# Mamba stage of an audio tower: u x B and the scan of a state as two instructions of half the channels each

**Trace summary.** How to read it: one execution, slowest core, us unless ns; L and a number is a source line. 1 busy time by engine, 2 the same in 40 slices (tenths; PEclk the granted TensorE clock), 3 DMA queues, 4 the chain that set the end, 5 groups by cost and what they waited for, 6 DMA issues and landing times.

```text
span 3368.8 us, 37131 instructions
## 1 busy us (share of the span) xinstructions
PE 2901.0 (86%) x8904; PEld 1496.9 (44%) x8904; DVE 2715.1 (81%) x2808; ACT 1940.8 (58%) x3598; POOL 1999.1 (59%) x916
## 2 busy tenths in 40 slices
PE   4888658999999999999999999999999986888775
PEld 2566423443444334444434444443444433777654
DVE  3655649999999999999999999999999994445456
ACT  2545446667676767666676767676666763444322
POOL 0000008888888787878888887878788882000121
PEclk8877679999999999999999999999999997777688
DMA  9000003333333333333333333333333332000012
GB/s 278 0 0 0 27 26 79 79 80 78 93 72 90 73 84 76 95 81 78 80 79 94 70 91 72 84 85 87 83 77 82 80 80 98 4 7 6 7 40 67
DMA packets 130535, 232.61 MB, mean 69 GB/s; under 512 B 16931, under 2 KB 121368, under 8 KB 129763
## 3 DMA queue, kind: packets, MB, share of 16 engines
q10 hardware_dynamic: 105600, 180.95, 22.3%
q1 hardware_dynamic: 22038, 46.21, 4.4%
q0 software_dynamic: 2752, 4.04, 0.4%
HBM read 202.18 MB, written 29.46 MB: 69 GB/s over the span
## 4 chain that ended last, share of the span: by engine, by line
DVE 30%; PE 29%; POOL 15%; ACT 12%; issue 9%; DMA 3%; ACTq 1%; DVEq 1%; POOLq 0%; SPq 0%
DVE arena L2005 14%; POOL arena L1667 13%; DVE ps L1994 9%; PE ps L942 5%; DMA arena<-bc_rows 2%; PE ps L1102 2%; PE ps L906 2%; PE ps L1090 2%; ACT L1514 1%; POOL arena L1647 1%; ACT L1476 1%; PE ps L1173 1%; PE ps L787 1%; PE ps L779 1%; ACT arena L1380 1%
## 5 line engine op out<-in xcount | busy, mean ns | idle before, releaser
L1667 POOL TENSOR_TENSOR arena<-arena 128x968 f32<-128x968 f32 x640 | 1572.4, 2485 | 144.3 <-DVE arena L2005 134.7
L2005 DVE TENSOR_TENSOR_SCAN arena<-arena,ps 128x968 f32<-128x968 f32 x560 | 1215.0, 2170 | 80.0 <-POOL arena L1667 33.1
L942 PE MATMUL ps<-arena,ident 128*128 128x484 f32 x2560 | 1142.4, 571 | 43.1 <-POOL arena L1667 43.0
L1443 ACT ACTIVATE arena<-arena,nega 128x480 f32<-128x480 f32 x1280 | 809.1, 686 | 372.4 <-DVE arena L2005 146.8
L942 PEld LDWEIGHTS ps<-arena,ident 128*128 128x128 f32 x2560 | 477.9, 190 | 535.0 <-issue 459.0
L1994 DVE TENSOR_TENSOR ps<-arena,ps 128x968 f32<-128x968 f32 x560 | 654.8, 1169 | 36.1 <-PE ps L933 19.4
L898 PE MATMUL ps<-arena,wk 128*128 128x484 f32 x640 | 289.8, 575 | 5.8 <-ACT arena L1366 5.8
L1688 POOL DMA_INDIRECT s_rows<-arena x32 | 34.3, 1072 | 367.4 <-DVE arena L2182 360.1
L933 PE MATMUL ps<-arena,sel 128*128 128x484 bf16 x560 | 208.2, 372 | 50.7 <-DVE ps L1994 46.7
L1641 POOL TENSOR_TENSOR arena<-arena 128x484 f32<-128x484 f32 x40 | 44.3, 1108 | 315.3 <-ACT arena L1393 315.3
L1626 POOL PARTITION_ALL_REDUCE arena<-arena x1 | 0.4, 380 | 389.0 <-DVE arena L1930 389.0
(11 more groups left out here) (327 smaller groups left out, 4185.9 us busy)
## 6 DMA issues: line engine op xcount, KB each, us to landing
arena<-bc_rows ACTq DMA_DIRECT2D x720, 242.0 KB, 3.3
s_rows<-xs SPq DMA_DIRECT2D x1, 17424.0 KB, 48.5
arena<-w_dram SPq DMA_DIRECT2D x2, 2048.0 KB, 10.4
wp<-layers_dram SPq DMA_DIRECT2D x5, 518.0 KB, 3.7
wo<-layers_dram SPq DMA_DIRECT2D x5, 514.5 KB, 4.6
wk_rows<-arena SPq DMA_DIRECT2D x10, 256.0 KB, 2.0
wk<-wk_rows SPq DMA_DIRECT2D x5, 512.0 KB, 4.5
arena<-moe_rows_dram SPq DMA_DIRECT2D x1, 2560.0 KB, 18.3
```

The source lines that it names most:

```text
L942: mm = nc.tensor.matmul(bank(Y + i), ident[:], gq[:, n % DB, i, :], start=(n == 0), stop=False)
L1443: a = nc.scalar.activation(dA[:, n % DB, i, :].rearrange("p (b t) -> p b t", b=GB)[:, :, 1:T], dt[:, par, i, :].rearrange("p (b t) -> p b ...
L1667: nc.gpsimd.tensor_tensor(gq[:, n % DB, :, :], hs[:, n % DB, :, :], cb[:, n % DB:n % DB + 1, :].to_broadcast([P, 2, N]), ALU.mult)\
L2005: nc.vector.tensor_tensor_scan(hs[:, n % DB, :, :].rearrange("p i t -> p (i t)"), dA[:, n % DB, :, :].rearrange("p i t -> p (i t)"), pdb.r ...
```

**Starting point.**

| what | value |
|---|---|
| median time of three runs | 3376.67 us |
| profiled execution: its time, its span | 3370.6 us, 3368.8 us |
| PE (TensorE matmul) busy | 2901.0 us, 86% |
| DVE (VectorE) busy | 2715.1 us, 81% |
| POOL (GpSimd) busy | 1999.1 us, 59% |
| ACT (ScalarE) busy | 1940.8 us, 58% |
| granted TensorE clock, mean | 0.924 of full speed |
| chain that ended last | DVE 30%, PE 29%, POOL 15%, ACT 12%, issue 9% |

**Computes.**

```python
def _mamba(x, in_w, conv_w, conv_b, xproj_w, dtproj_w, dtproj_b, A_log, D_skip, out_w):
    ...
    dt = jax.nn.softplus(dtr @ dtproj_w.T + dtproj_b)
    A = -jnp.exp(A_log)
    dA = jnp.exp(dt[..., None] * A)
    dBx = dt[..., None] * Bs[:, :, None, :] * xc[..., None]

    def step(h, inp):
        dA_t, dBx_t, C_t = inp
        h = dA_t * h + dBx_t
        return (h, jnp.einsum('bds,bs->bd', h, C_t))
    ...
    y = jnp.swapaxes(ys, 0, 1) + D_skip * xc
    y = y * jax.nn.silu(z)
    return y @ out_w.T
```

**Modification.** The product u x B and the scan of a state, each one VectorE instruction over both halves of the channels before, become two, one for each half, in the order product 0, product 1, scan 0, scan 1. States 5 and 11, whose product comes from GpSimd, keep one scan over both halves. The first half's product waits for the first half of the scan of the state before it, the second half's for the second. The scan names the waits for dA and for the ring of `hs` ahead of the one for the product. Counters of the two semaphores run in halves; the other engines wait for both halves as before.

```diff
-        db = ps[:, DBP:DBP + 2, :].rearrange("p k n -> p (k n)")[:, 0:2 * N]
...
-        s_db = count("s_db", STATES - NP, credit=1)
+        s_db = count("s_db", 2 * (STATES - NP), credit=2)
...
-        s_h = count("s_h", STATES, credit=DB)
+        s_h = count("s_h", 2 * STATES, credit=2 * DB)
...
-                pe.wait_ge(s_db.sem, s_db.at(j + n // STATES, ORD[n % STATES]))
+                pe.wait_ge(s_db.sem, s_db.at(j + n // STATES, 2 * ORD[n % STATES]))
...
-                act.wait_ge(s_h.sem, s_h.at(j, n + 1 - DB))
+                act.wait_ge(s_h.sem, s_h.at(j, 2 * (n + 1 - DB)))
...
-                    pool.wait_ge(s_h.sem, s_h.at(j, n + 1))
+                    pool.wait_ge(s_h.sem, s_h.at(j, 2 * n + 2))
...
             def scan_db(j, par, n):
-                if n == 0:
-                    dve.wait_ge(p_u.sem, p_u.at(j))
-                dve.wait_ge(s_h.sem, s_h.at(j, n))
-                dve.wait_ge(s_b.sem, s_b.at(j, ORD[n] + 1))
-                nc.vector.tensor_tensor(db.rearrange("p (i t) -> p i t", i=2), u[:, par, :, :],
-                                        ps[:, BB:BB + 1, 0:N].to_broadcast([P, 2, N]), ALU.mult)\
-                    .then_inc(s_db.sem, 1)
+                for i in range(2):
+                    if n == 0 and i == 0:
+                        dve.wait_ge(p_u.sem, p_u.at(j))
+                    if i == 0:
+                        dve.wait_ge(s_b.sem, s_b.at(j, ORD[n] + 1))
+                    dve.wait_ge(s_h.sem, s_h.at(j, 2 * n - 1 + i))
+                    nc.vector.tensor_tensor(bank(DBP + i), u[:, par, i, :], bank(BB), ALU.mult).then_inc(s_db.sem, 1)
 
             def scan_h(j, n):
+                dve.wait_ge(s_da.sem, s_da.at(j, n + 1))
+                dve.wait_ge(s_gq.sem, s_gq.at(j, n + 1 - DB))
                 if n in PSET:
                     dve.wait_ge(s_pd.sem, s_pd.at(j, PSET.index(n) + 1))
+                    nc.vector.tensor_tensor_scan(hs[:, n % DB, :, :].rearrange("p i t -> p (i t)"),
+                                                 dA[:, n % DB, :, :].rearrange("p i t -> p (i t)"),
+                                                 pdb.rearrange("p i t -> p (i t)"),
+                                                 0.0, ALU.mult, ALU.add).then_inc(s_h.sem, 2)
                 else:
-                    dve.wait_ge(s_db.sem, s_db.at(j, ORD[n] + 1))
-                dve.wait_ge(s_da.sem, s_da.at(j, n + 1))
-                dve.wait_ge(s_gq.sem, s_gq.at(j, n + 1 - DB))
-                nc.vector.tensor_tensor_scan(hs[:, n % DB, :, :].rearrange("p i t -> p (i t)"),
-                                             dA[:, n % DB, :, :].rearrange("p i t -> p (i t)"),
-                                             pdb.rearrange("p i t -> p (i t)") if n in PSET else db,
-                                             0.0, ALU.mult, ALU.add).then_inc(s_h.sem, 1)
+                    for i in range(2):
+                        dve.wait_ge(s_db.sem, s_db.at(j, 2 * ORD[n] + 1 + i))
+                        nc.vector.tensor_tensor_scan(hs[:, n % DB, i, :], dA[:, n % DB, i, :], bank(DBP + i),
+                                                     0.0, ALU.mult, ALU.add).then_inc(s_h.sem, 1)
```

**Outcome.** New time over old: 0.995, so faster.

The changed kernel takes 3361.45 us (median of 9 runs, 3357.15 to 3369.2), the kernel before 3377.26 us beside it (9 runs, 3372.95 to 3392.67). The ratio is 0.995, with a 95% interval of 0.9934 to 0.9966: 16 us faster, where 75 us were forecast. The profiled execution of the changed kernel has a span of 3359.0 us against 3368.8 us. These are two lines of its page, the busy time of each engine and the chain that ended last.

What follows compares the result with a forecast made beforehand. VectorE's product and scan were taken to bound the Mamba rounds: 3.48 us a state falling to 3.28 us, 0.20 us over 560 states, 112 us, two thirds kept as 75 us, giving 3302 us, range 3245 to 3368.

Steps and rivals of the forecast that it cites:

- the pace of VectorE: Product and scan on VectorE after the change: products 1.10 us, half scans 2.09 us and some 0.09 us more, 3.28 us a state.
- the tails of dependent instructions and the 0.19 us gaps: Between VectorE's product and scan: dependent starts at 2.20 and 1.20 us, at times 0.19 us idle, all should be hidden.
- The way to be slower that it named: VectorE's halves are not overlapped and each costs its whole duration: 3.68 us a state, about 3450 us; slower had chance 0.09.
- The 3.48 us for a state before the change: VectorE's product, scan and idle time before them, 3.55 us, less 0.06 us of waiting for GpSimd.
- the 112 us: Whole gain on VectorE if all lies on the path: 0.20 us a state over 560 states.
- eight: Waits of the product and scan halves after the change, in place of five before.
- I take two thirds of the gain: 75 us: Share of the 112 us over the Mamba rounds expected to shorten the kernel, as not all lies on the path.
- should count whole: Last third of a round: the chain runs through product and scan, so VectorE's gain there counts in full.
- the chain of waits: Through product and scan in a round's last third; mostly GpSimd, ScalarE, TensorE and the load of C in the first two.
- nearly level: First two thirds of a round: GpSimd, ScalarE, TensorE and the load of C almost match VectorE, which will meet waits.
- GpSimd's, which the change doesn't touch: Idle time before VectorE's product and scan that waits for GpSimd: 15.2 / 243 = 0.06 us a state, left out of the gain.

**Why the prediction was right on VectorE's pace and wrong on the gain.**

The prediction was 3302 us, with 3245 to 3368 us as its range; 3361 us were measured. The time lies inside the range, but the gain was 16 us and not 75 us.

Right: the pace of VectorE. The prediction gave a state 3.28 us after the change, by two product halves of 0.55 us and two scan halves of about 1.09 us; it takes 3.25 us (the two products 1.12 to 1.14 us, the two scans 2.12 us). It said that the tails of dependent instructions and the 0.19 us gaps would be hidden; both are. The way to be slower that it named, halves that don't overlap and cost 3.68 us for a state, didn't come about.

Two slips in its sum are small. The 3.48 us for a state before the change hold (6.7 + 2.6) / 243 = 0.04 us of waits for TensorE and ScalarE, which the change can't hide any more than the wait for GpSimd that was taken off; without them the 112 us would have been some 21 us less. And a state has seven waits after the change, not eight.

Wrong: the step "I take two thirds of the gain: 75 us", and with it the claim that in the last third of a round the gain "should count whole". About one seventh of the 112 us was kept. The step rested on the chain of waits, which in the kernel before runs through product and scan late in the round. That chain says what ended last; it doesn't say how close the next limit is. The next limit was 0.40 us away in a round of 57.65 us. Late in the round, from the next input norm to the product of the gate, where the gain was to count whole, 0.23 us of a round came.

The main cause: a second limit stood 0.40 us behind VectorE's product and scan, at a round of 57.25 us. It is TensorE's program, which runs in order, together with GpSimd's product with C where a scan blocks it. TensorE was busy about 53.4 us of the 57.65 us of a round, and of its idle time only a small part waited for VectorE's product u x B: 11.5 us between 1000 and 2000 us, where 17.35 rounds lie, 0.66 us a round. The change brought that down to 4.3 us, by 0.41 us a round, and the round got shorter by 0.40 us. TensorE's other waits stayed or grew: for GpSimd's product with C 20.7 us instead of 19.1 us, for the product of the gate 22.2 us instead of 19.4 us. The rest of VectorE's gain came back as waits of its own: for the matmul that spreads B 25.9 us instead of 6.7 us, for the matmul ahead of the gate 10.4 us instead of 2.0 us.

Four things show that this is a limit and not a coincidence. Three quite different kernels end at the same round: the new order of waits alone (57.26 us, 3.41 us for a state), the split alone (57.26 us) and both together (57.25 us, 3.25 us for a state). With half of the convolution's matmuls left out, the kernel before keeps its round of 57.65 us, and the changed kernel goes from 57.25 to 56.62 us; in total the change was then worth 39 us instead of 16. With GpSimd's own product u x B halved in the changed kernel, nothing moved (57.25 us). And with the two scans that block GpSimd reading PSUM instead of SBUF, the changed kernel fell to 3325 us and its round to 56.15 to 56.26 us, with no wait for GpSimd's product left in VectorE or TensorE and TensorE's own work unchanged, while VectorE's waits for the matmul that spreads B rose from 25.9 to 41.3 us in 1000 us.

The half of the round from the MLP's norm to the next input norm (28.94 us before, 28.88 us after) has two limits, where the prediction saw engines "nearly level" and gave no number for them: TensorE's queue (0.81 us of VectorE's waits, new), and GpSimd's product with C, which takes 4.2 us instead of 2.3 us where it meets a scan with both inputs in SBUF, and then holds up VectorE by 0.99 us. A second such meeting lies between the product of the gate and the MLP's norm, where GpSimd's product takes 3.9 us. Taking both away gave 0.44 us in the half and 0.66 us there. The prediction counted the wait of 0.99 us as "GpSimd's, which the change doesn't touch", and for the usual rounds that was right. It isn't a matter of GpSimd's amount of work: with half of its product u x B left out the wait stayed.

A smaller part of the gain wasn't foreseen at all. In the kernel before the same meeting went the other way in 5 of the measured rounds: the scan took 4.28 us instead of 2.15 us and the round 1.00 us more. In the changed kernel none of the measured rounds did. Over 38 rounds, 0.40 us each makes 15.2 us and the five rounds 5 us, together 20.2 us, against 19.6 us measured between the same points of the two traces. That the change itself keeps the scan from losing is possible, since the split alone shows no such round either and the order alone only one of this kind, the last, but these are single executions, and how often it happens was not measured further. With half of the convolution's matmuls left out of the kernel before, 13 of 38 rounds were long.

What stays open: with three loads lightened (convolution, x projection and MLP) in both kernels, they are 87 us apart, and how that divides between the split and the blocked scans isn't known, since those blocked in nearly every round of the kernel before there. What part ScalarE's table loads have in the half from the MLP's norm to the next input norm isn't known either, as they were only shortened together with TensorE's work. The load of C was in no run varied by itself; DMA had 3% of the chain that ended last before and 1% after. And with the new order of waits alone the median fell by only 9 us, 3380.62 to 3371.62 us, though its undisturbed round is that of the whole change.

**What to carry to other kernels.**

Ahead of a change that speeds up the engine that bounds a loop, add up the idle time of the next engine that the instructions to be made faster release. Here, in this one case, that sum was 0.66 us a round and 0.40 us came of it, where the faster product and scan by themselves would have given 2.8 us. TensorE's wait for the product of the gate (19.4 us in 1000 us) isn't in the sum: that product isn't made faster, and in the changed kernel it waits for a matmul itself. Such a sum holds only as long as that engine's own work and its other waits stay: with the blocking of GpSimd taken away the round fell by another 1.0 to 1.1 us. Where an engine waits for its own last result and for others, try naming the others first; that alone took away gaps of 0.19 us here and reached the round of the whole change, though not its whole gain in the median time. Measure loops by their period in the trace, as the stages around them scattered by more than the gain.

**What the runs showed of the hardware.**

- A scan of 128x968 with both inputs in SBUF and a GpSimd product of 128x968 exclude each other: one takes 2.15 or 2.28 us, the other up to 4.2 or 4.3 us, about the time of both. With the scan 0.3 us ahead GpSimd took 3.9 us; with GpSimd 0.54 us ahead the scan took 3.8 us; with recorded starts within 0.03 us either one paid. With the scan's second input in PSUM both run at their own speed (2.19 and 2.30 us).
- A scan that follows its product directly starts 1.20 us after it; with two more waits named behind the one for the product there were 0.19 us of idle time in between in 77 of 243 cases (14.7 us in 1000 us), and with the order alone changed such a gap no longer appears among the waits.
- Halving a VectorE instruction cost little: two products of 484 columns let the next start after 1.12 to 1.14 us, one dependent product of 968 columns after 1.20 us; two scans take 2.12 us, one dependent scan 2.20 us.
